# Output projection and second MLP layer of a transformer block: weight halves as one 512-column moving side, bank halves added by VectorE

### What does this kernel compute?

```python
mod = silu(c) @ W_mod + b_mod
sh_msa, sc_msa, g_msa, sh_mlp, sc_mlp, g_mlp = split(mod, 6)
x = x + g_msa * attention(layernorm(x) * (1 + sc_msa) + sh_msa)    # ... @ W_out + b_out at its end
x = x + g_mlp * (gelu((layernorm(x) * (1 + sc_mlp) + sh_mlp) @ W1 + b1) @ W2 + b2)
```

### What was edited?

The high and low halves of `w_out` and `w2` now lie side by side in SBUF, `[hi | lo]` for each chunk of 128 rows. For each term, a_hi meets both halves in one 512-column product that fills the whole bank: the left half of the bank collects a_hi·w_hi and the right half a_hi·w_lo. a_lo meets w_hi as before, in 256 columns, into the left half. At eviction VectorE adds the bias to the left half and then, in a second addition that waits for the first through the new semaphore `sum_begun`, the right half.

```diff
-        wout_hi, wout_lo = (sb(f"wout_{k}", [P, PAIRS, DIM], F32R) for k in ("hi", "lo"))
+        wout, w2 = (sb(n, [P, c, 2, DIM], F32R) for n, c in (("wout", PAIRS), ("w2", MC)))
+        wout_hi, wout_lo = (wout[:, :, i, :] for i in range(2))
+        w2_hi, w2_lo = (w2[:, :, i, :] for i in range(2))
-        w2_hi, w2_lo = (sb(f"w2_{k}", [P, MC, DIM], F32R) for k in ("hi", "lo"))
...
+            def two_columns(bank, terms, done, first, final):
+
+                both, left = dense[bank][:, :, :].rearrange("p a b -> p (a b)"), dense[bank][:, 0, :]
+                n = len(terms)
+                for i, (a_hi, a_lo, w) in enumerate(terms):
+                    pe_mm(both, a_hi, w.rearrange("p a b -> p (a b)"), first and i == 0, False)
+                    last = pe_mm(left, a_lo, w[:, 0, :], False, final and i == n - 1)
+                if done is not None:
+                    last.then_inc(done, 1)
...
-                three_products(dense[bank][:, 0, :],
-                               [(att_hi[:, t, c, :], att_lo[:, t, c, :], wout_hi[:, c, :], wout_lo[:, c, :])
-                                for c in pairs], o_done[t] if final else None, first, final)
+                two_columns(bank, [(att_hi[:, t, c, :], att_lo[:, t, c, :], wout[:, c, :, :]) for c in pairs],
+                            o_done[t] if final else None, first, final)
...
-                    three_products(dense[bank][:, 0, :],
-                                   [(g_hi[:, m, tok], g_lo[:, m, tok], w2_hi[:, m, :], w2_lo[:, m, :])
-                                    for m in (2 * u, 2 * u + 1)], ff2_done[t] if u == 3 else None, u == 0, u == 3)
+                    two_columns(bank, [(g_hi[:, m, tok], g_lo[:, m, tok], w2[:, m, :, :]) for m in (2 * u, 2 * u + 1)],
+                                ff2_done[t] if u == 3 else None, u == 0, u == 3)
...
-            def add_bias(t, bank, done, bias, dst, made, turn):
+            def add_bias(t, bank, done, bias, dst, made, turn, begun):
+
                 dve.wait_ge(done[t], turn.made)
-                nc.vector.tensor_tensor(dst[:, t, :], dense[bank][:, 0, :], bias[:, :], ALU.add).then_inc(made[t], 1)
+                nc.vector.tensor_tensor(dst[:, t, :], dense[bank][:, 0, :], bias[:, :], ALU.add).then_inc(sum_begun, 1)
+                dve.wait_ge(sum_begun, begun)
+                nc.vector.tensor_tensor(dst[:, t, :], dst[:, t, :], dense[bank][:, 1, :], ALU.add).then_inc(made[t], 1)
```

More of the change, by code:

```diff
@@ L95, in apart, with dit_block_kernel @@
         engine.sem_inc(passed, 1)
-def dit_block_kernel(nc, x, cond, w_mod, b_mod, w_qkv, w_out, b_out, w1, b1, w2, b2, out):
+def dit_block_kernel(nc, x, cond, w_mod, b_mod, w_qkv, w_out, b_out, w1, b1, w_2, b2, out):
     ctx = ExitStack()
@@ L207, in dit_block_kernel @@
         g_hi_made, g_lo_made, att_lo_made = sems("g_hi_made", 4), sems("g_lo_made", 4), sems("att_lo_made", 4)
-        o_biased, y_biased = sems("o_biased", 2), sems("y_biased", 2)
+        o_biased, y_biased, sum_begun = sems("o_biased", 2), sems("y_biased", 2), sem("sum_begun")
         var1_made, rstd1_made, var2_made, rstd2_made = sem("var1_made"), sem("rstd1_made"), sems("var2_made", 2), sems("rstd2_made", 2)
@@ L227, in dit_block_kernel @@
         by_rows += [((w1_hi, w1_lo), w1, slice(c, c + 1), slice(n, n + HALF)) for c in range(DC) for n in range(0, MLP, HALF)]
-        by_rows += [((w2_hi, w2_lo), w2, slice(i, i + 2), slice(0, DIM)) for i in range(0, MC, 2)]
+        by_rows += [((w2_hi, w2_lo), w_2, slice(i, i + 2), slice(0, DIM)) for i in range(0, MC, 2)]
         small_sources = []
@@ L960, in ln2_rows, with project_biased, mlp_biased @@
                 normalise(rows, t, mv2, rstd2, xn2, xn2_made)
-            def project_biased(t, this, banks=BANK):
-                add_bias(t, banks[f"o{t}"], o_done, bout_bc, o_buf, o_biased, this)
-            def mlp_biased(t, prev, stores, banks=BANK):
+            def project_biased(t, this, begun, banks=BANK):
+                add_bias(t, banks[f"o{t}"], o_done, bout_bc, o_buf, o_biased, this, begun)
+            def mlp_biased(t, prev, stores, begun, banks=BANK):
                 if t == 0:
                     dve.wait_ge(stored, stores)
-                add_bias(t, banks[f"ff2_{t}"], ff2_done, b2_bc, y_buf, y_biased, prev)
+                add_bias(t, banks[f"ff2_{t}"], ff2_done, b2_bc, y_buf, y_biased, prev, begun)
             def gated_sum(t, buf, biased, gate, gated, addend, dst, made, turn):
@@ L1013, in first_step @@
                 split_low(V_PARTS + 10)
-                project_biased(0, this)
+                project_biased(0, this, 1)
                 split_low(V_PARTS + 11)
@@ L1019, in first_step @@
                 ln2_rows(0, this)
-                project_biased(1, this)
+                project_biased(1, this, 2)
                 ln2_stats(1, this)
@@ L1056, in step @@
                 turn_rows1(far)
-                mlp_biased(0, prev, stores)
+                mlp_biased(0, prev, stores, dve.snap(s * 4 - 1))
                 att_low(0, 0, this)
                 att_low(0, 1, this)
-                mlp_biased(1, prev, stores)
+                mlp_biased(1, prev, stores, dve.snap(s * 4))
                 att_low(1, 0, this)
                 att_low(1, 1, this)
-                project_biased(0, this)
+                project_biased(0, this, dve.snap(s * 4 + 1))
                 ln2_stats(0, this)
                 ln2_rows(0, this)
-                project_biased(1, this)
+                project_biased(1, this, dve.snap(s * 4 + 2))
                 ln2_stats(1, this)
@@ L1071, in last_step @@
                 prev, this, _ = turns(dve, STEPS - 1)
+                sums_before = 4 * (STEPS - 2) + 2
                 count_halves(dve, STEPS - 1, this)
@@ L1094, in last_step @@
                 att_low(1, 1, this)
-                project_biased(0, this, LAST_BANK)
+                project_biased(0, this, sums_before + 1, LAST_BANK)
                 ln2_stats(0, this, x2_last)
-                project_biased(1, this, LAST_BANK)
+                project_biased(1, this, sums_before + 2, LAST_BANK)
                 dve.wait_ge(gate1_in, 32 * STEPS)
@@ L1103, in last_step @@
                 ln2_stats(1, this, x2_last)
-                mlp_biased(0, prev, 16 * (STEPS - 1), LAST_BANK)
+                mlp_biased(0, prev, 16 * (STEPS - 1), sums_before + 3, LAST_BANK)
                 scale_last(0, this)
@@ L1109, in last_step @@
                     low_part(h2_lo, h2, h2_hi, h2_hi_made, h2_lo_made, this.made + t, slice(t * P, (t + 1) * P))
-                mlp_biased(1, prev, 16 * (STEPS - 1), LAST_BANK)
+                mlp_biased(1, prev, 16 * (STEPS - 1), sums_before + 4, LAST_BANK)
                 for u in range(4):
                     split_gelu(u, this)
-                mlp_biased(0, this, 16 * STEPS, END_BANK)
-                mlp_biased(1, this, 16 * STEPS, END_BANK)
+                mlp_biased(0, this, 16 * STEPS, sums_before + 5, END_BANK)
+                mlp_biased(1, this, 16 * STEPS, sums_before + 6, END_BANK)
                 dve.wait_ge(gate2_in, 32 * STEPS)
```

### Where does the old version spend its time?

The page is one execution under the profiler, slowest core; times in us unless marked ns, Lnnn a source line. Parts: engine busy times, 40 slices in busy tenths (PEclk is TensorE's granted clock), DMA queues, the critical chain, the costliest instruction groups (busy, mean ns, idle before and its releaser), DMA issues.

```text
span 686.8 us, 20499 instructions
## 1 busy us (share of the span) xinstructions
PE 665.0 (97%) x8462; PEld 620.2 (90%) x8462; DVE 465.5 (68%) x876; ACT 308.3 (45%) x537; POOL 235.1 (34%) x327
## 2 busy tenths in 40 slices
PE   5989999999999999999999999999999999999996
PEld 5868899999989999998999989999998999999896
DVE  4594856849486684957758495684948668495664
ACT  3573625336163452626345262533616345262632
POOL 2033333342423334233332433334242333423422
PEclk9999999999999999999999999999999999999999
DMA  8543142341514225151432514133151422515101
GB/s 266 172 134 78 48 128 75 128 102 61 137 34 142 83 99 130 52 144 34 137 92 92 123 45 139 60 127 102 61 137 36 141 83 98 131 54 143 35 1 47
DMA packets 98850, 67.46 MB, mean 98 GB/s; under 512 B 55056, under 2 KB 93392, under 8 KB 98832
## 3 DMA queue, kind: packets, MB, share of 16 engines
q1 hardware_dynamic: 98832, 67.21, 33.6%
HBM read 44.25 MB, written 22.94 MB: 98 GB/s over the span
## 4 chain that ended last, share of the span: by engine, by line
PE 72%; DVE 14%; ACT 10%; issue 3%; DMA 1%; SPq 1%; POOL 0%; DVEq 0%; POOLq 0%
PE dense L376 63%; PE att L376 5%; DVE probs L843 5%; DVE row_max L838 4%; ACT L695 3%; PE scores L376 3%; ACT h_hi L667 2%; ACT gelu L695 2%; DVE h_lo L910 2%; ACT probs L676 2%; DVE h L880 2%; DMA qk<-in_L_cond_W_mod_dram 1%; PE probs_t_ps L376 1%; PE probs_t_ps L463 0%; DVE w_lo L981 0%
## 5 line engine op out<-in xcount | busy, mean ns | idle before, releaser
L376 PE MATMUL dense<-h_hi,wqkv_hi 128*128 128x256 f32 x512 | 149.1, 291 | 0.8 <-DVE h_lo L910 0.8
L376 PE MATMUL dense<-h_lo,wqkv_hi 128*128 128x256 f32 x512 | 145.6, 284 | 0.0
L376 PE MATMUL dense<-h_hi,wqkv_lo 128*128 128x256 f32 x512 | 145.5, 284 | 0.0
L663 ACT ACTIVATE qk<-dense 128x512 f32<-128x512 f32 x128 | 74.8, 599 | 140.4 <-PE dense L376 140.4
L1186 POOL TENSOR_TENSOR probs<-probs,row_inv 128x512 f32<-128x512 f32 x64 | 69.0, 1081 | 175.8 <-DVE row_inv L851 175.8
L376 PEld LDWEIGHTS dense<-h_hi,wqkv_hi 128*128 128x128 f32 x512 | 98.8, 193 | 6.0 <-ACT gelu L695 2.3
L376 PEld LDWEIGHTS dense<-h_lo,wqkv_hi 128*128 128x128 f32 x512 | 98.9, 193 | 0.0
L376 PEld LDWEIGHTS dense<-h_hi,wqkv_lo 128*128 128x128 f32 x512 | 98.8, 193 | 0.0
L663 ACT ACTIVATE att_hi<-att 128x512 fp32r<-128x512 f32 x64 | 34.9, 596 | 114.5 <-PE att L376 114.5
L376 PE MATMUL dense<-h_hi,w_hi 128*128 128x256 f32 x256 | 74.1, 289 | 5.5 <-ACT gelu L695 3.8
L376 PE MATMUL dense<-wout_hi,att_hi 128*128 128x256 f32 x256 | 74.1, 290 | 1.3 <-DVE w_lo L981 0.8
(11 more groups left out here) (105 smaller groups left out, 1554.1 us busy)
## 6 DMA issues: line engine op xcount, KB each, us to landing
probs_t<-turned_rows SPq DMA_DIRECT2D x112, 128.0 KB, 2.8
gate<-gate_rows SPq DMA_DIRECT2D x64, 128.0 KB, 3.1
turned_rows<-xn SPq DMA_DIRECT2D x14, 512.0 KB, 2.7
turned_rows<-probs SPq DMA_DIRECT2D x14, 512.0 KB, 2.7
x_ln<-in_x_dram SPq DMA_DIRECT2D x18, 256.0 KB, 3.0
x_res<-in_x_dram SPq DMA_DIRECT2D x16, 256.0 KB, 2.7
features<-x_ln SPq DMA_DIRECT2D x60, 64.0 KB, 2.2
h<-features SPq DMA_DIRECT2D x60, 64.0 KB, 2.5
```

The lines of the kernel that those rows point to most:

```text
L376: return nc.tensor.matmul(ps, a, b, start=start, stop=stop)
L663: nc.scalar.activation(dst, src, ACT.Copy).then_inc(made, 1)
```

### What were the times without the change?

| what | value |
|---|---|
| time, median of 3 runs (lowest to highest) | 688.35 us (688.25 to 689.24) |
| the profiled execution's own time | 688.64 us |
| its span | 686.8 us |
| granted TensorE clock, mean | 0.999 |
| busy: TensorE products, VectorE, ScalarE, GpSimd | 97%, 68%, 45%, 34% |
| chain that ended last: TensorE, VectorE, ScalarE | 72%, 14%, 10% |

### What did the forecast say?

The prediction took VectorE to close the loop's cycle, although TensorE streams almost without a gap. A loss of 3.8 us over 14 steps plus about 0.6 us at the end led to 692.5 us, between 686.5 and 697.

### Did it help?

The kernel now needs 1.4% more time.

The kernel became slower: 698.69 us (median of four runs, 697.97 to 699.26) against 688.61 us of before in the same measurement, ratio 1.0145 with a 95% interval of 1.0127 to 1.0162. That is a loss of 1.5%, small but clear of the noise. The forecast was 692.5 us with a range that ended at 697 us: the direction was right, the size was not.

The account below looks back on a forecast made before the run.

Parts of the forecast that it names:

- the two additions after the attention: VectorE's serial tail, from bias to modulation before the first maximum: two dependent second additions, about 0.45 us each, add 0.90 us.
- 0.38 us that VectorE had to spare: Between the modulation and the first maximum: VectorE's slack, about 0.38 us including 0.30 us of idling, absorbs part of the delay.
- this path would start 0.25 us earlier: VectorE's tail after the second attention product: starts 0.25 us earlier because 20 shortened TensorE terms precede that product.
- each 0.0125 us shorter: TensorE's terms: one 512-column and one 256-column product take 0.3475 us, 0.0125 us less than three 256-column products.
- TensorE's gain would turn into waiting: TensorE's wait for the Gelu: the later first maximum delays it, so 0.40 us saved per step becomes waiting.
- 0.27 us a step: First maximum in the loop: comes 0.90 - 0.25 - 0.38 = 0.27 us later per cycle, 3.8 us over 14 steps.
- The 0.6 us forecast for the end of the program: The last step's additions at the very end: cost about another 0.6 us.

### Why the prediction had the direction and missed the size

The main cause of the slowdown is VectorE's second addition at eviction, in two places of its order. With the three narrow products of before and only a second dependent operation of the same size at each eviction, the kernel took 698.57 us, as much as the changed kernel with 698.69 us; with the wide products and a single addition it took 685.8 us, 0.4% less than before. One place is the serial tail of a step, from the attention to the first maximum of the next step's scores, which a Gelu and with it TensorE wait for. The other is ahead of the subtractions that make `att_lo`, the low part of the attention's result, which the output projection waits for.

- **That the two additions after the attention lie on the path that closes the loop was right, and so was their price.** The prediction counted 0.45 us each and took off 0.38 us that VectorE had to spare there, 0.52 us in all. The stretch from the second attention product to the first maximum went from 12.50 to 13.04 us, by 0.54 us, and its 0.30 us of idling disappeared. With the second layer alone changed, so without these two additions, that stretch was 12.50 us again, and the kernel took 690.79 us.
- **That this path would start 0.25 us earlier is the step that failed.** A term now is one 512-column and one 256-column product, where it was three 256-column products. The prediction took 20 such terms, each 0.0125 us shorter, off the time before the step's second attention product, with which this path begins. The second attention product came 0.10 us later instead (17.81 us after TensorE's wait for a Gelu, not 17.71 us). Two errors made up this 0.35 us, by some 0.12 and 0.24 us.
- **The first error is a mis-sized term.** 0.0125 us was worked out from two runs of equal products, 512 columns every 0.2275 us and 256 columns every 0.12 us. Where the two alternate, a term takes 0.353 us and not 0.3475 us; in the kernel with wide products and a single addition 20 terms gained 0.13 us, 0.0065 us each. So what one start less gives back was taken at twice its size, 0.25 us for 20 terms and not 0.13 us. The Trainium skill, page "TensorE: Matmul & The Clock Gate", section "Back-to-back issue gap", gives N / 2.4 + 2.5 ns from start to start for an isolated product at 2.4 GHz. It adds that in a stream of weight loads and products both set the spacing. By the formula a saved start would be worth 2.5 ns, as an estimate. The traces differ from the formula: a 256-column product takes 120 ns, 13 ns over its columns at 2.4 GHz (granted clock 0.999), and the start saved in the mixed order was worth 6.5 ns.
- **The second error is a wait that was not looked for.** The prediction asked only what the additions after the attention delay. The second addition of the first MLP tile stands ahead of the two subtractions that make att_lo, and the output projection needs att_lo. TensorE reached the output projection before att_lo was there: its first product started 0.30 us behind the product before it, where 0.12 us was due, and the first term behind the gap took 0.07 us more than the others. Moving that one addition behind the subtractions, with nothing else changed, closed the gap, brought the second attention product forward from 17.81 to 17.57 us, the step from 41.40 to 41.17 us and the time to 695.07 us.
- **That TensorE's gain would turn into waiting was right.** Its wait for the Gelu grew from 0.27 to 0.56 us in each of 14 steps, since that Gelu hangs on the first maximum: from the first maximum to the product after the wait it is 10.55 to 10.57 us in all six kernels.
- **The sum.** Predicted were 0.27 us a step and 0.6 us at the end. Measured were 0.62 us a step, so 8.7 us in 14 steps. With the two errors put right the prediction's own sum comes to 0.27 + 0.12 + 0.24 = 0.63 us a step, so the direction was no luck. The rest of the loss, beyond the 14 steps, is read from single profiles: one wait of 1.1 us for a transfer, and a first step that ended 0.6 us later. That the change caused these two is not shown: in the kernel with the moved addition the first step is the same code, and it ended 0.2 us earlier than before the change. The 0.6 us forecast for the end of the program does not show, since the last step was 0.1 us shorter, with its wide products and its additions together.

What stays open is the transfer. In the first loop step the 512 KB write of the turned probabilities landed after 4.3 us, not 2.7 us, in the profiled execution of the changed kernel and, with 4.2 us, in that with the moved addition, and not in the other four. It was not tried what delays it.

### What carries over to other kernels?

An operation that is added on an engine with 30% of idle time is not free where it stands in a serial chain that closes the loop: it costs its length less what the chain had to spare, here 0.54 us of 0.90 us for two. Ask for each copy of it who waits for what stands behind it on the same engine, not only who waits for its own result. A merged product saves a start and not columns: 6.5 ns here, against 450 ns for the addition that it asked for, so, as an estimate from these two, one addition has to be hidden or paid for by some 70 merged products. Here each addition came with eight.

### What was not expected of the hardware?

Products of 512 and of 256 columns that alternate start 0.353 us apart by the pair, some 5 ns more than the sum of what each takes among its equals (0.2275 and 0.12 us), at a granted clock of 1.000.
